# Dense parts between four edge sweeps split in trios of node groups, and the first two stages of an edge sort joined in one block

## The edit

Reading the edges, the histogram by source and all of `group_points` become one block; targets are split first, and the pairs to be stored are formed after the histogram. Tables in device memory and the tiles that are stored to them get 128 partitions for 125 (the last rows zero). The parameters and lists of the last three layers are loaded during the sweep of the fourth attention layer, into memory that it no longer needs, and what is worked out from them (lists by source, relation weights, the sum of input and bias) is put between the blocks of that sweep on VectorE. The blocks behind the attention become four, each with one sweep except the last. In them a trio of groups at a time passes through VectorE, ScalarE (squares and root of the normalisation, copies) and TensorE, and is stored when it is ready. The product with the layer's own features and its bias is formed during or ahead of a sweep for the dense step behind it. In the diff, empty lines are left out.

```diff
+def read_sync(k, sp):
+    p = k.inputs
+    for n, name in enumerate(("dst", "src", "edge_type_8")):
+        sp.dma_start(k.raw[:, n, :], p[name].rearrange("(p c) -> p c", p=LP)).then_inc(k.loaded.sem, 16)
+    for n in range(4):
+        sp.dma_start(k.by_source.rearrange("(p c) v -> p (c v)", p=P)[:, n * KS // 2:(n + 1) * KS // 2],
+                     k.zeros[:, 0:KS].bitcast(F32)).then_inc(k.stored.sem, 16)
+    for to, what in first_loads(k, p):
+        sp.dma_start(to, what).then_inc(k.weights_in.sem, 16)
+    sp.wait_ge(k.stored.sem, k.stored.at(64))
...
+def read_vector(k, dve):
+    nc, ch = k.nc, k.dve_step
+    dve.wait_ge(k.loaded.sem, k.loaded.at(48))
+    nc.vector.tensor_copy(k.src[:, :], k.raw[:, 1, :])
+    nc.vector.tensor_copy(k.kind[:, :], k.raw[:, 2, :])
+    ch(dve, nc.vector.tensor_copy(k.dst[:, :], k.raw[:, 0, :]))
+    split(k, dve, k.dst[:, :], k.dst_group[:, :], k.dst_place[:, :], CE)
+    dve.sem_inc(k.targets_split.sem, 1)
+    out = slice(0, CE)
+    split(k, dve, k.src[:, :], k.key[0:LP, out], k.t0[0:LP, out], CE)
+    ch(dve, nc.vector.memset(k.key[0:LP, CE:CMID], -1.0))
...
+def pairs_vector(k, dve):
+    nc, ch = k.nc, k.dve_step
+    place = k.t0[0:LP, 0:CE]
+    ch(dve, nc.vector.scalar_tensor_tensor(place, k.kind[:, :], 128.0, place, ALU.mult, ALU.add))
+    ch(dve, nc.vector.tensor_scalar(k.pair[:, :, 0], place, 1.0, None, ALU.add))
+    ch(dve, nc.vector.tensor_copy(k.pair[:, :, 1], k.dst[:, :]))
+    ch(dve, nc.vector.tensor_scalar(k.va[:, :], k.src[:, :], MID, None, ALU.subtract))
...
     with nc.Block() as block:
+        @block.sync
+        def _(sp):
+            read_sync(k, sp)
 
         @block.vector
         def _(dve):
+            read_vector(k, dve)
             with dve.Fori(0, turns) as t:
                 for h in range(2):
                     dve.wait_ge(k.summed.sem, 2 * t + (k.summed.base + h + 1))
                     one_hots(t, h)
+            pairs_vector(k, dve)
...
-    place(k, LP, CMID, G, 26, True, KS, k.sgroup, lambda pool: group_points(k, pool, 0),
-          lambda pool: (group_points(k, pool, 1), heads_apart(k, pool)))
+    place(k, LP, CMID, G, 26, True, KS, k.sgroup, lambda pool: group_points(k, pool),
+          lambda pool: (heads_apart(k, pool), k.pool_step(pool, k.nc.gpsimd.memset(k.h_first[96:P, :, :], 0.0))))
...
-    table = k.table.rearrange("(l g) f -> l g f", l=L)
+    table = k.table.rearrange("(l g) f -> l g f", l=P)
...
+    k.pool_step(pool, nc.gpsimd.memset(k.h[96:P, :, :], 0.0))
...
+def prefetch_sync(k, sp):
+    p = k.inputs
+    sp.wait_ge(k.freed.sem, k.freed.at(1))
+    sp.wait_ge(k.scattered.sem, k.scattered.at(16 * CE))
+    loads = [(k.sorted_pair, k.by_source.rearrange("(p c) v -> p c v", p=P)),
...
+    for to, what in loads:
+        sp.dma_start(to, what).then_inc(k.loaded.sem, 16)
...
+def beside_fourth_sweep(k, dve, n):
+    if n == 20:
+        lists_by_source(k, dve)
+    if 24 <= n < 32:
+        relation_weights(k, dve, [n - 24])
+    if n == 36:
+        y = k.y[0:L, :, :]
+        k.dve_step(dve, k.nc.vector.tensor_tensor(y, y, row(k.bias[0:L, :], G), ALU.add))
...
+def centre(k, dve, x, q):
+    nc, g = k.nc, trio(q)
+    k.dve_step(dve, nc.vector.tensor_reduce(k.total_of[:, g], x[:, g, :], AX.X, ALU.add))
+    nc.vector.scalar_tensor_tensor(x[:, g, :], col(k.total_of[:, g], D), -1.0 / D, x[:, g, :], ALU.mult,
+                                   ALU.add).then_inc(k.centred.sem, 1)
...
+def spread(k, act, x, q, scale, bias):
+    nc, g = k.nc, trio(q)
+    for n in range(g.start, g.stop):
+        last = nc.scalar.activation(k.squares[:, n % TRIO, :], x[:, n, :], ACT.Square, accum_out=k.square_of[:, n:n + 1])
+    k.act_step(act, last)
+    nc.scalar.activation(k.square_of[:, g], k.square_of[:, g], ACT.Sqrt, bias=bias,
+                         scale=scale).then_inc(k.rooted.sem, 1)
...
+def transpose_trio(k, pe, x, bank, q):
+    g = trio(q)
+    for n in range(trio_size(q)):
+        last = k.nc.tensor.transpose(turned_in(k, bank, q)[:, L * n:L * (n + 1)], x[:, g.start + n, :],
+                                     k.ident[0:L, 0:L])
+    last.then_inc(k.turned.sem, 1)
...
+def multiply_trio(k, pe, xt, weight, bank, q):
+    for n in range(trio_size(q)):
+        last = k.nc.tensor.matmul(result_in(k, bank, q)[:, D * n:D * (n + 1)], xt[:, L * n:L * (n + 1)], weight,
+                                  start=True, stop=True)
+    last.then_inc(k.multiplied.sem, 1)
...
+def lift_trio(k, act, xt, bank, q):
+    k.nc.scalar.copy(xt[:, 0:L * trio_size(q)], turned_in(k, bank, q)).then_inc(k.lifted.sem, 1)
...
+def store_trio(k, sp, q):
+    table = k.table.rearrange("(l g) f -> l g f", l=P)
+    sp.dma_start(table[:, trio(q), :], k.x[:, trio(q), :]).then_inc(k.stored.sem, 16)
...
+def relations_layer(k):
+    nc = k.nc
+    blocks = cuts(KS)
+    x, y, z, w = k.x[0:L, :, :], k.y[0:L, :, :], k.z[:, :, :], k.w[:, :, :]
+    STAGES = len(k.stage)
+    def halves(g):
+        at = 1024 * (1 + g % 2)
+        return [k.ps[0:L, at + 512 * n:at + 512 * (n + 1)] for n in range(2)]
+    with nc.Block() as block:
+        @block.gpsimd
+        def _(pool):
+            k.pool_step(pool, nc.gpsimd.memset(k.eps[:, :], 1e-5))
+            for n in range(STAGES):
+                k.pool_step(pool, nc.gpsimd.memset(k.stage[n][96:P, :], 0.0))
+            nc.gpsimd.memset(k.x[96:P, :, :], 0.0).then_inc(k.pool_done.sem, 1)
+            for n in range(STAGES):
+                pool.wait_ge(k.tabled[n].sem, k.tabled[n].at(16 * len(range(n, G, STAGES))))
+            sweep_gpsimd(k, pool, k.rows, k.table_rel, k.skind, blocks)
+        @block.sync
+        def _(sp):
+            table = k.table_rel.rearrange("(l g r) f -> l g (r f)", l=P, r=REL)
+            for g in range(G):
+                sp.wait_ge(k.first_half.sem, k.first_half.at(g + 1))
+                sp.wait_ge(k.second_half.sem, k.second_half.at(g + 1))
+                sp.dma_start(table[:, g, :], k.stage[g % STAGES][:, :]).then_inc(k.tabled[g % STAGES].sem, 16)
+        @block.vector
+        def _(dve):
+            ch = k.dve_step
+            def norm(q):
+                g = trio(q)
+                dve.wait_ge(k.rooted.sem, k.rooted.at(q + 1))
+                ch(dve, nc.vector.reciprocal(k.square_of[:, g], k.square_of[:, g]))
+                nc.vector.tensor_tensor(x[:, g, :], y[:, g, :], col(k.square_of[:, g], D), ALU.mult).then_inc(
+                    k.normed.sem, 1)
+            def evict(q):
+                for n in range(trio_size(q)):
+                    g = TRIO * q + n
+                    dve.wait_ge(k.multiplied.sem, k.multiplied.at(g + q + 1))
+                    if g >= STAGES:
+                        dve.wait_ge(k.tabled[g % STAGES].sem, k.tabled[g % STAGES].at(16 * (g // STAGES)))
+                    nc.vector.tensor_copy(k.stage[g % STAGES][0:L, 4 * D:], halves(g)[1]).then_inc(
+                        k.second_half.sem, 1)
+                dve.wait_ge(k.multiplied.sem, k.multiplied.at(trio(q).stop + q + 1))
+                nc.vector.tensor_copy(w[:, trio(q), :], result_in(k, 6, q).rearrange("p (g f) -> p g f", f=D)).then_inc(
+                    k.taken.sem, 1)
+            total(k, lambda ins: ch(dve, ins))
+            for q in range(TRIOS):
+                g = trio(q)
+                last = nc.vector.tensor_tensor(
+                    z[:, g, :].rearrange("p g (e c) -> p (g e) c", c=C),
+                    k.ps[0:L, g.start * D:g.stop * D].rearrange("p (a c) -> p a c", c=C),
+                    col(k.r100[:, g.start * HEADS:g.stop * HEADS], C), ALU.mult)
+            ch(dve, last)
+            dve.sem_inc(k.emptied.sem, 1)
+            dve.wait_ge(k.pool_done.sem, k.pool_done.at(1))
+            for q in range(TRIOS + 2):
+                if q < TRIOS:
+                    ch(dve, nc.vector.tensor_tensor(y[:, trio(q), :], y[:, trio(q), :], z[:, trio(q), :], ALU.add))
+                    centre(k, dve, y, q)
+                if 1 <= q <= TRIOS:
+                    norm(q - 1)
+                if q >= 2:
+                    evict(q - 2)
+            dve.wait_ge(k.multiplied.sem, k.multiplied.at(G + TRIOS + 1))
+            for n in range(2):
+                ch(dve, nc.vector.tensor_copy(k.w_cat_t[:, n * D:(n + 1) * D], k.ps[:, 512 * n:512 * n + P]))
+            dve.sem_inc(k.taken.sem, 1)
+            ch(dve, nc.vector.tensor_tensor(k.beta[0:L, :], k.beta[0:L, :], k.bias1[0:L, :], ALU.add))
+            ch(dve, nc.vector.tensor_tensor(k.bias_l[0:L, :], k.bias_l[0:L, :], k.bias_r[0:L, :], ALU.add))
+            def beside(n):
+                if n == 10:
+                    ch(dve, nc.vector.tensor_tensor(w, w, x, ALU.add))
+                if n == 14:
+                    ch(dve, nc.vector.tensor_tensor(w, w, row(k.beta[0:L, :], G), ALU.add))
+            sweep_vector(k, dve, k.rows, k.sloc, blocks, False, beside)
+        @block.scalar
+        def _(act):
+            def lift(q):
```

(230 more changed lines are left out.)

565 lines of the change are left out of this document (269 added, 296 removed).

## What the kernel has to compute

```python
def gat_conv(x, src, dst, W, a_src, a_dst, bias):
    n = x.shape[0]
    h = (x @ W).reshape(n, H, C)
    alpha_src = jnp.einsum('nhc,hc->nh', h, a_src)
    alpha_dst = jnp.einsum('nhc,hc->nh', h, a_dst)
    e = jax.nn.leaky_relu(alpha_src[src] + alpha_dst[dst], NEG_SLOPE)
    emax = jax.ops.segment_max(e, dst, num_segments=n)
    ...
    alpha = ex / denom[dst]
    msg = h[src] * alpha[:, :, None]
    out = jax.ops.segment_sum(msg, dst, num_segments=n)
    return out.reshape(n, H * C) + bias
...
# L0: four gat_conv (self loops added), relu between
# L1: h = x @ W[r] for 8 relations; sum h[edge_type, dst] over src; / degree; norm; + x @ self loop
# L2: mean of x[dst] over src; relu(x @ Wl + bl + agg @ Wr + br); / (row norm + 1e-6)
# L3: mean of h[src] over dst; concat([h, h_N]) @ W.T + b
x = _layernorm(x + L0(x)); x = _layernorm(x + L1(x)); x = _layernorm(x + L2(x)); x = _layernorm(x + L3(x))
```

## Where the time went without the edit

| what | us |
|---|---|
| median of the runs | 5176.24 |
| the profiled execution | 5174.97 |
| its span | 5173.3 |
| GpSimd busy (68% of the span) | 3537.5 |
| TensorE busy (51%) | 2629.4 |
| VectorE busy (45%) | 2304.3 |
| ScalarE busy (11%) | 557.6 |
| last gather of the fourth attention layer | 3064.2 |
| first gather of the relation layer | 3285 |
| end | 5173.3 |

### Profiler output for the unedited kernel

One profiled execution on the slowest core, in us unless ns is written; L12 is line 12 of the kernel. 1 busy time (PEld: TensorE's weight loads), 2 busy tenths in 40 slices (PEclk: granted clock), 3 DMA queues, 4 the chain that ended last, 5 costly groups with the idle time before them and its releaser, 6 DMA issues. The chain is left out here.

```text
span 5173.3 us, 64774 instructions
## 1 busy us (share of the span) xinstructions
PE 2629.4 (51%) x20860; PEld 2418.8 (47%) x20861; DVE 2304.3 (45%) x3069; ACT 557.6 (11%) x1074; POOL 3537.5 (68%) x3522
## 2 busy tenths in 40 slices
PE   3855144654735456454546433566633333366664
PEld 3742044544735446444545431466632333266663
DVE  6999268632875248742686224111141111411113
ACT  1827000210002100110002100000000000100001
POOL 6777777777777777777777750477736777177772
PEclk9959566866569666785668756555555555555556
DMA  1000043113521144112531122211111111111111
GB/s 36 3 2 2 2 107 96 52 53 64 137 57 54 53 89 121 47 54 52 115 94 52 53 48 69 76 53 53 53 23 58 53 53 53 18 53 53 53 53 27
DMA packets 159366, 290.23 MB, mean 56 GB/s; under 512 B 64458, under 2 KB 90024, under 8 KB 158914
## 3 DMA queue, kind: packets, MB, share of 16 engines
q0 software_dynamic: 109824, 199.76, 18.5%
q1 hardware_dynamic: 49340, 87.69, 4.8%
HBM read 261.73 MB, written 25.06 MB: 55 GB/s over the span
## 5 line engine op out<-in xcount | busy, mean ns | idle before, releaser
L1350 POOL DMA_INDIRECT held<-table,tsrc x1760 | 1752.4, 996 | 536.2 <-issue 534.7
L1405 PE MATMUL ps<-rows_of,member 128*125 128x128 f32 x2544 | 855.2, 468 | 670.3 <-DMA rows_of<-table,sdst 330.5
L1405 PEld LDWEIGHTS ps<-rows_of,member 128*125 128x125 f32 x2544 | 639.6, 328 | 695.8 <-issue 695.8
L1405 PE MATMUL ps<-held,member 128*125 128x128 f32 x3520 | 595.1, 337 | 645.6 <-DVE held L1383 484.3
L1405 PEld LDWEIGHTS ps<-held,member 128*125 128x125 f32 x3520 | 545.0, 243 | 667.1 <-issue 667.1
L1350 POOL DMA_INDIRECT rows_of<-table_rel,skind x416 | 392.4, 943 | 348.0 <-ACTq L1445 221.6
L1719 PE MATMUL ps<-scores_src,y 125*128 125x100 bf16 x5376 | 453.5, 253 | 278.4 <-DVE y L1664 278.4
L1350 POOL DMA_INDIRECT rows_of<-table,tsrc x440 | 415.1, 943 | 249.1 <-issue 133.8
L1719 PEld LDWEIGHTS ps<-scores_src,y 125*128 125x128 bf16 x5376 | 407.9, 121 | 293.0 <-issue 293.0
L1350 POOL DMA_INDIRECT rows_of<-table,sdst x416 | 392.5, 943 | 216.5 <-issue 126.5
L1383 DVE TENSOR_TENSOR held<-held,ps 128x1024 f32<-128x1024 f32 (+2 forms) x228 | 268.8, 1179 | 607.7 <-DMA held<-table,tsrc 607.7
(11 more groups left out here) (394 smaller groups left out, 3260.3 us busy)
## 6 DMA issues: line engine op xcount, KB each, us to landing
h<-place_list SPq DMA_DIRECT2D x112, 500.0 KB
held<-table,tsrc POOLq DMA_INDIRECT x1760, 2.5
table_rel<-stage SPq DMA_DIRECT2D x50, 250.0 KB
rows_of<-table,tsrc POOLq DMA_INDIRECT x440, 2.5
rows_of<-table_rel,skind POOLq DMA_INDIRECT x416, 2.5
rows_of<-table,sdst POOLq DMA_INDIRECT x416, 2.5
by_source<-pair,row_of POOLq DMA_INDIRECT x325
table<-h SPq DMA_DIRECT2D x24, 187.5 KB
```

The costliest lines, as they stand in the source:

```text
L1350: nc.gpsimd.indirect_dma_start(rows[n % slots][:, b * D:(b + 1) * D], None, table, bass.IndirectOffsetOnAxis(ap=index[:, i + b:i + b + 1], ...
L1405: last = nc.tensor.matmul(k.ps[0:L, bass.ds(to_acc[b], D)], one, rows[n % slots][:, b * D:(b + 1) * D], start=False, stop=False, skip_grou ...
```

## Measured

Change in run time: -4.6%.

The changed kernel takes 4935.52 us (median of four runs, 4933.89 to 4941.13), the kernel before on the same chip 5176.05 us: a ratio of 0.954 with a 95% interval of 0.9523 to 0.9556, or 240.5 us less.

The account below looks back on a forecast made before the run. GpSimd's gathers were taken to bound the kernel, so only the four stretches without gathers shrink: minus 121, 24, 50 and 48 us, and 4 less 3 at the beginning, about minus 245 us in all. Forecast 4930 us, range 4890 to 4985.

Parts of the forecast that it names:

- GpSimd's gathers are the bound: Last three sweeps: gathers run at a fixed pace in unchanged number; only four stretches without gathers, 525 us, can shrink.
- stores of 128 rows are faster: Ahead of the relation layer: 50 stores take 110 us; tables of 128 rows were expected to spread over more DMA engines.
- the first stretch: Ahead of the relation layer, 221 us: taken as 100, minus 121, with TensorE pacing at some 3 us a group, 75 us.
- the sweep's end: Ahead of the relation layer: some 13 us of the 221 us belong to the end of the sweep and stay.
- the second and third stretch: Second: VectorE stays the bound with about 45 us, minus 24; third: ScalarE and VectorE share trios of about 4.5 us, minus 50.
- the tail: Behind the last sweep: trios of about 2.5 us and a small last store for 16 us, minus 48.
- the sweeps stay as they are: Last three sweeps: each is a row of gathers at a fixed pace, whose number the change leaves alone.
- the beginning: Joined first block: histogram starts 18 us earlier, group_points still lasts to about 54 us; minus 4, less 3 for clearing.
- nothing would change in the attention: Attention layers: nothing changes, since GpSimd is never idle there.
- ScalarE might reload its table: Counter-case: 1.28 us per switch, prefetch delaying gathers; about 200 reloads cost 256 us, bringing about 5187 us; given little chance.

## Afterwards

### Why the prediction held, and where its terms were off

The main cause of the gain, stated outright: the sweeps of gathers bound the kernel, and the change shortens the four stretches in which no gather runs, from 525 to 281 us, while the number of gathers stays. The largest piece is the stretch ahead of the relation layer, 222.5 to 120.4 us, and two causes in it are shown by runs. Stores of 128 rows in place of 125, put into the kernel before alone, took it from 5179.1 to 5115.4 us and the stretch to 160.7 us, 62 us less. Loads, lists and weights hidden under the fourth attention sweep are worth 46.8 us: put back behind it, the changed kernel took 4982.3 us and the stretch 169.2 us, 49 more. The two come to 111 us, 9 more than the stretch lost. So by this estimate, which takes them as adding up, the work in trios brought nothing there. With the trios in place the rows are worth less, since the products then go slower: with stores of 125 rows the changed kernel's stretch was 141.5 us, only 21 more.

The other three stretches gave 142 us together, and no run takes their causes apart. The traces show 61 us less work for VectorE in them and 81 us less time around it. Of the latter, 41 us lie between VectorE's last step and the next sweep or the end (15.0 us became 1.8 us twice, and 17.1 became 2.5), where the store of all 25 groups gave way to that of a last small part. The two tables were also given 128 rows for 125, and how much is due to that and how much to the trios is open.

The forecast was 4930 us, between 4890 and 4985, and the kernel took 4935.5. Its steps, one by one:

- That GpSimd's gathers are the bound and only the stretches between them count: right. From the last attention gather on, the stretches and sweeps sum to the difference of the spans (-233.8 of -233.9 us).
- That stores of 128 rows are faster, being spread over more DMA engines: right, and shown from both sides for the relation table. With 125 rows the DMA share was 0.32 over the products and the changed kernel took 4960.7 us; with 128 rows in the kernel before, share and rate doubled (0.29 to 0.62, 106 to 238 GB/s). By the Trainium skill, DMA: Bandwidth & Descriptors, section Why a DMA increments its semaphore by 16 and not by 1, a transfer is split over the largest number of engines up to 16 that divides the slowest dimension of both its sides. That dimension is the rows here, which by that rule gives 5 engines for 125 rows and 16 for 128. The share of 0.32 agrees with 5 of 16.
- That the first stretch would fall by 121 us to 100, with TensorE setting the pace of the products at 3 us a group, 75 us: too much, it fell by 102. This is the term that was mis-sized most, and its mechanism was wrong: TensorE did not set the pace. The products took 82 us, 3.3 us a group, and TensorE was busy for 62.8 of them. VectorE normalises the next trio only after copying out the last one, so TensorE stands for 3 us a trio, and its granted clock was 0.83. With the copies one trio later the products took 54 us, 2.2 us a group, and the kernel 4911.7 us. The old block-wise products, with stores of 128 rows, also took 54 us. The products are 7 of the 20 us by which the stretch was forecast too short. The other 13 lie on the way to the first copied product and behind the last, where the sum left 12 us beside the 13 of the sweep's end and the kernel took 25: the first trio has to pass through the chain by itself (12 us), and clearing rows on GpSimd, 10.9 us in all, which the forecast did not count there, held VectorE's first step for 5.6 us:

```profile
3088.61 0.56 DVE L1884 TENSOR_TENSOR y<-y,z 125x384 f32<-125x384 f32 x1 [5.62 <-POOL x L1836]
```

- That the second and third stretch would give 24 and 50 us and the tail 48: they gave 29.3, 60.0 and 52.9, 20 us more together. VectorE's work of 45 us in the second was forecast right (45.3), and the store at the end gave 14.6 us for the 16 forecast; where the other surplus comes from no run shows. It made up for the 19 us that the first stretch lacked, so that the sum came so near to the measured time is luck in part.
- That the sweeps stay as they are: wrong by 10 us. Three additions of 125 x 3200 numbers that were moved beside them each held up a gather for 3 us; the relation sweep grew from 518.0 to 524.3 us and the last from 548.0 to 551.3. With these and a fourth one in the attention left out, and what they add missing from the result, the two sweeps took 518.0 and 547.9 us again and the kernel 4921.9 us.
- That the beginning would give 4 us less 3 us for clearing a tile, and that nothing would change in the attention: about right at the end, by a wrong way, and so by luck. The first store by source came 10.6 us earlier, not 4. Clearing rows on GpSimd took 2.9 us of that, and the gathers of the fourth attention layer, 574.2 us for 569.0, another 5; the rest is within the spread of the traces. Most of these 5 us are the addition beside that sweep: with it left out the gathers took 570.4 us, with all the hidden work moved behind the sweep 570.8. The loads and lists cost nothing there that shows. The head start itself is not from joining two blocks: with the blocks apart the store came as early, at 125.1 us. What is left is the order of the queue, where the stores that the block waits for now go ahead of the loads that nobody needs yet (2 us to issue for 15.9); no run put the old order back alone.
- That ScalarE might reload its table at each switch between square, root and copy: did not happen. The trace shows one reload of 1.28 us behind the attention, as before.

### What to carry to other kernels

When one engine sets the pace and its amount of work is fixed, look at the stretches where it stands, and in each at the last wait: here a store of 125 rows, padded to 128, gave 64 us by itself in the kernel before, and 21 to 25 us where something else had come to set the pace. Work moved under a busy stretch is worth its length (47 us for 52 us of it), but what it shares with the bounding engine has a price, so break up or reshape the wide operations that go beside it. In a software pipeline, put the step that the slowest engine waits for ahead of the copies out of its last results; one turn of distance was worth 24 us here. The stretch whose chain runs through such a pipeline should be forecast by the order of work on each engine, and not by the busy time of one.

### What the runs showed of the hardware

- A VectorE addition with both inputs in SBUF, 3.48 us long, holds up the indirect gather that GpSimd is writing: 3.80 to 4.16 us for 0.94 us in the four cases of the changed kernel, and the long gathers are gone where the additions are left out. The Trainium skill, SBUF — State Buffer, section Who interferes with whom, says that such an operation contends with GpSimd instructions that read SBUF, and names the writing of descriptors as not stalled by it, as inferred; for these indirect gathers the trace shows the stall.
- Short waits cost TensorE more than their length: with waits of 3 us in each trio the granted clock was 0.83 on average over the products and TensorE busy for 62.8 us; without them 1.00 and 49.8 us for the same products. In the kernel before it was 0.79 and 61.9 us while the products waited for stores, and 1.00 and 50.4 us with stores of 128 rows.
- Stores of 125 rows moved 106 to 127 GB/s at a share of the DMA engines of 0.29 to 0.32, with runs of 2 or 4 KB; stores of 128 rows 234 and 238 GB/s at 0.58 and 0.62, where the products set the pace.
- Four stores of zeros took 15.9 us to issue behind 20 loads in one queue, and 2 us behind the first three of them; the 17 loads behind the stores were then issued without a stall. Why the queue stalls in the one order only is not shown.
